# A four-layer graph network on one core: the first diagonal block kept in its slot, x loaded in pieces, row sums gathered on VectorE, twelve visits shared by layers 0 and 1

### Which function is being tuned?

```python
def layer0(h, A, W, b):
    A_hat = A + eye(n)
    d = A_hat.sum(axis=1) ** -0.5
    return (d[:, None] * A_hat * d[None, :]) @ h @ W.T + b
def layer1(h, A, ...):
    msg = relu(A @ h @ W_msg.T + b_msg)
    return gru_cell(msg, h, W_ih, W_hh, b_ih, b_hh)
def layer2(h, A, W_in, W_out):
    return message(h, A, W_in) + message(h, A.T, W_out)   # each A divided by its row sums
def layer3(x, A, alpha, W, b):
    A1 = alpha * A with (1 - alpha) added on the diagonal
    return relu((A1 / A1.sum(axis=1)) @ x @ W.T + b)
for layer in (layer0, layer1, layer2, layer3):
    h = maximum(layernorm(x), 0)
    x = x + layer(h, adj, ...)
```

### What does the change do?

Loads have two new kinds. A block of kind "keep", here (0, 0), is loaded and summed by TensorE (its sums go through `a_high` and `a_low`), and stays in its slot; its layer-0 visit, of kind "again", issues no load, and is the first of all products. Three blocks below the diagonal (`FULL`) are summed by ScalarE or VectorE from a load of their own. x comes in eight pieces, each some units before its rows are normalized. The row sums that TensorE made are taken out of PSUM by VectorE (`row_gather`) and no longer by ScalarE, and `rpart` holds three rows' sums at a time. The order of the sweep is new, and the blocks (0..5, 6) and (0..5, 7) are multiplied behind it, in visits that serve layer 0 and layer 1 at once; layers 1 and 2 share ten blocks and no longer fifteen. When no accumulator has rested for two units, the rule for choosing the one that leaves its bank now takes one that has rested less.

```diff
+SUM_ROWS = 3
...
+        self.summed = kind in ("both", "keep")
...
+KEEP = ((0, 0),)
+FULL = ((6, 5), (7, 5), (7, 6))
+HALF = 5
+TAIL_COLUMN = 4
+def sums_of(i):
+    return [Load("keep" if (i, j) in KEEP else "sum", i, j) for j in range(NG)
+            if j >= i or (i, j) in FULL]
 def sweep():
-    out = [Load("sum", 0, j) for j in range(NG)]
+    out = sums_of(0)
+    out = [*out[1:3], out[0], *out[3:]]
     def multiply(i, k):
-        out.append(Load("both" if i > k else "use", i, k, [L0]))
-    sums = [Load("sum", i, j) for i in range(1, NG) for j in range(i, NG)]
-    done, due = 0, LEAD
-    for k in range(NG - 2):
-        for n, i in enumerate([k + 1, *range(k + 1), *range(k + 2, NG)]):
-            rate = (NG - 1 - LEAD) / HALF if k == 0 and n < HALF else (NG - 1 - k - (n >= HALF)) / NG
-            while done < round(due - 1e-6):
-                out.append(sums[done])
-                done += 1
+        kind = "again" if (i, k) in KEEP else "both" if i > k and (i, k) not in FULL else "use"
+        out.append(Load(kind, i, k, [L0]))
+    sums = [x for i in range(1, NG) for x in sums_of(i)]
+    ends = [sum(len(sums_of(i)) for i in range(1, k + 2)) for k in range(NG - 1)]
+    done, due = 0, 0
+    def add_sums(until):
+        nonlocal done
+        while done < min(round(until - 1e-6), len(sums)):
+            out.append(sums[done])
+            done += 1
+    for k in range(TAIL_COLUMN):
+        for n, i in enumerate([k, k + 1, *range(k), *range(k + 2, NG)]):
             multiply(i, k)
+            if n < HALF:
+                rate = (ends[k] - due) / (HALF - n)
+            else:
+                rate = RATE[k]
             due += rate
-    multiply(7, 6)
-    out += sums[done:]
-    for i in range(6):
-        multiply(i, 6)
-    for i in range(6):
-        multiply(i, 7)
-    for i, k in ((6, 6), (6, 7), (7, 7)):
-        multiply(i, k)
+            add_sums(due)
+    for what in TAIL_ORDER.split():
+        if what == "s":
+            add_sums(done + 1)
+        else:
+            multiply(int(what[0]), int(what[1]))
+    assert done == len(sums), (done, len(sums), due)
     return out
+RATE = [0.8, 0.7, 0.7, 0.7]
+TAIL_ORDER = "54 s 64 s 74 04 s 14 s 24 s s s s 65 75 76 66 77 67 34 44 05 15 25 35 45 55"
...
-    use([L1], *((i, j) for j in range(NG) for i in range(2)))
+    for i in range(5, -1, -1):
+        use([L0, L1], (i, 7), (i, 6))
+    use([L1], *((i, j) for j in range(5, -1, -1) for i in range(2)))
     for i in range(2, NG):
-        use([L1], *((i, j) for j in range(max(i - 2, 0), NG)))
-        use([L1, L2], *((i, j) for j in range(i - 2)))
+        use([L1], *((i, j) for j in range(5 if i < 6 else 7, max(i - 4, -1), -1)))
+        use([L1, L2], *((i, j) for j in range(i - 3)))
     turn(7, *range(6))
-    use([L2], (7, 5), (6, 4), (6, 5))
...
+LAST = [[u for u, x in enumerate(LOADS) if x.summed and x.i == g and x.j >= g - 1] for g in range(NG)]
+COLUMN = [[u for u, x in enumerate(LOADS) if x.summed and x.j < x.i - 1 and x.j == k] for k in range(NG)]
+WITH = {g: next(f for f in range(NG) if LAST[f] == LAST[g]) for g in range(NG)}
+ROWS, COLUMNS = sorted(set(WITH.values()) - ({0} if not LAST[0] else set())), [k for k in range(NG) if COLUMN[k]]
+SUMMED = {g: max([*LAST[g], *(u for us in COLUMN for u in us if WITH[LOADS[u].i] == g)]) for g in ROWS}
+ADD_AT = {k: after(COLUMN[k][-1], 2) for k in COLUMNS}
+READ_AT = {g: max([after(SUMMED[g], 2) if g else SUMMED[g] + 3, *(ADD_AT[k] for k in COLUMNS if k < g - 1)]) for g in ROWS}
+SPREAD_AT = {g: after(next(u for u in SPLIT_UNITS if u >= READ_AT[g]), 1) if g else READ_AT[g] + 1 for g in ROWS}
+ROW_END = [1 + max(u for u, x in enumerate(LOADS) if x.kind in ("sum", "keep") and x.i == g) for g in range(NG)]
+SAVE_AT = [max(ROW_END[g], after(SPREAD_AT[WITH[g]], 1) if g else 0) for g in range(NG)]
...
-                    idle = [k for k in idle if held[k].last + BANK_REST < u]
+                    rest = max(n for n in range(BANK_REST + 1) if any(held[k].last + n < u for k in idle))
+                    idle = [k for k in idle if held[k].last + rest < u]
                     k = max(idle, key=lambda k: next(v for v in visits_of[k] if v >= u))
                     r = held.pop(k)
+                    r.needed = u
...
-ROW_HIGH_AT, ROW_LOW_AT = 2, 3
+ROW_HIGH_AT = [1, 2, 2, 2, 2, 3, 3, 3]
 ROW_NORM_AT = -5
-BIAS_AT = [SAVE_AT[g] + 8 for g in range(NG)]
+BIAS_AT = [SAVE_AT[g] + 3 for g in range(NG)]
 NORM_UNIT = [max(SAVE_AT[g] + ROW_NORM_AT, 4) for g in range(NG)]
+X_AHEAD, ROWS_UNIT, PARAMS_UNIT = 4, 12, SWEEP * 2 // 3
 DEGREES_AT = SWEEP + 4
-SPAN = {L0: 2, L1: 4, L2: 2, L2T: 2, L3: 2}
+SPAN = {L0: 2, L1: 5, L2: 2, L2T: 2, L3: 2}
...
-                read_out(sp, BEFORE[unit])
-                sp.dma_start(slot(unit), source).then_inc(landed[SLOT[unit]], 16)
-                if unit == 2:
-                    sp.dma_start(group(x, 0), x_in[:, 0:GB, :]).then_inc(x_loaded, 16)
-                if unit == 8:
-                    sp.dma_start(x[:, GB:, :], x_in[:, GB:, :]).then_inc(x_rest, 16)
-                if unit == 12:
+                if at.kind != "again":
+                    read_out(sp, BEFORE[unit])
+                    sp.dma_start(slot(unit), source).then_inc(landed[SLOT[unit]], 16)
+                for g in range(NG):
+                    if unit == max(NORM_UNIT[g] - X_AHEAD, 1):
+                        sp.dma_start(group(x, g), x_in[:, g * GB:(g + 1) * GB, :]).then_inc(x_loaded[g], 16)
+                if unit == ROWS_UNIT:
                     for r in range(2):
                         sp.dma_start(brow[:, r, :], rows[r:r + 1, :].partition_broadcast(P)).then_inc(rows_in, 16)
                     sp.dma_start(alpha_col[:, :], alpha.partition_broadcast(P)).then_inc(rows_in, 16)
-                if unit == SWEEP // 2:
+                if unit == PARAMS_UNIT:
...
+                if unit in KEPT:
+                    pool.wait_ge(dve_unit, SPLIT_NO[KEPT[unit]] + 1)
...
-            def row_copy(g):
-                act.wait_ge(row_done, g)
-                wait(act, row_spread, g - 1)
-                nc.scalar.copy(rrow, gates_ps[0:1, 0, :]).then_inc(row_copied, 1)
...
-                dve.wait_ge(column_done, k + 1)
-                wait(dve, row_spread, k + 1)
-                if k == 0:
+                dve.wait_ge(pe_unit, SPLIT_NO[COLUMN[k][-1]] + 1)
+                if k == COLUMNS[0]:
                     ins = nc.vector.tensor_copy(rsums, gates_ps[0:NG, 1, :])
                 else:
                     ins = nc.vector.tensor_tensor(rsums, rsums, gates_ps[0:NG, 1, :], ALU.add)
                 ins.then_inc(rows_added, 1)
+                dve.wait_ge(rows_added, COLUMNS.index(k) + 1)
+            def row_gather(g):
+                wait(dve, row_spread, ROWS.index(g))
+                if not LAST[g]:
+                    ins = nc.vector.tensor_copy(rrow, rsums)
+                    ins.then_inc(row_gathered, 1)
+                    return
+                dve.wait_ge(pe_unit, SPLIT_NO[LAST[g][-1]] + 1)
+                if g < 2:
+                    ins = nc.vector.tensor_copy(rrow, gates_ps[0:NG, 0, :])
+                else:
+                    ins = nc.vector.tensor_tensor(rrow, rsums, gates_ps[0:NG, 0, :], ALU.add)
+                ins.then_inc(row_gathered, 1)
...
-                pe.wait_ge(row_copied, g)
-                wait(pe, rows_added, g - 1)
+                pe.wait_ge(row_gathered, ROWS.index(g) + 1)
+                wait(pe, rows_saved, g)
                 for b in range(GB):
-                    here = out_ps[:, g * GB + b:g * GB + b + 1]
-                    last = nc.tensor.matmul(here, rrow[:, bass.ts(b, P)], ident[0:1, 0:1], start=True, stop=g == 1)
-                    if g > 1:
-                        last = nc.tensor.matmul(here, rsums[:, bass.ts(b, P)], ident[0:NG, g:g + 1],
-                                                start=False, stop=True)
+                    for f in (f for f in range(NG) if WITH[f] == g):
+                        last = nc.tensor.matmul(out_ps[:, f * GB + b:f * GB + b + 1], rrow[:, bass.ts(b, P)],
+                                                ident[0:NG, f:f + 1], start=True, stop=True)
...
-                final, start, stop = BOTH_END[at.i] == unit, True, True
-                if final:
-                    sums, ones = gates_ps[0:1, 0, :], pick[:, NG - 1:NG]
-                elif at.kind == "both":
-                    sums, ones = gates_ps[0:NG, 1, :], pick[:, NG - 1 - at.i:2 * NG - 1 - at.i]
-                    start, stop = unit == COLUMN[at.j][0], unit == COLUMN[at.j][-1]
-                if at.kind == "both":
-                    if final:
-                        wait(pe, row_copied, at.i - 1)
-                    elif start:
-                        wait(pe, rows_added, at.j)
+                if at.summed:
+                    ends, column = unit in LAST[at.i], at.j
+                    group_of = LAST[at.i] if ends else COLUMN[column]
```

(93 more changed lines are left out.)

24 lines of the change are left out of this document (10 added, 14 removed).

### What did one profiled run look like?

The page is one execution under the profiler, slowest core; times in us unless marked ns, Lnnn a source line. Parts: engine busy times, 40 slices in busy tenths (PEclk is TensorE's granted clock), DMA queues, the critical chain, the costliest instruction groups (busy, mean ns, idle before and its releaser), DMA issues.

```text
span 1160.8 us, 13037 instructions
## 1 busy us (share of the span) xinstructions
PE 1064.5 (92%) x4632; PEld 819.5 (71%) x4632; DVE 865.7 (75%) x996; ACT 717.8 (62%) x1108; POOL 159.3 (14%) x113
## 2 busy tenths in 40 slices
PE   0498899999987989999999999999999999999998
PEld 0255576666665766777777788877878888887776
DVE  4466867887999858766657898686766666659997
ACT  4676765567688947664555676665655555546553
POOL 1113012323355101000011111011010101001000
PEclk9998988999999999999999999999999999999999
DMA  9999996987476957665555798796968685859884
GB/s 386 398 421 408 355 363 272 346 302 290 182 258 250 350 193 254 248 232 209 217 211 205 283 357 325 288 349 228 362 216 328 242 318 210 322 206 342 306 328 153
DMA packets 47151, 334.09 MB, mean 288 GB/s; under 512 B 5360, under 2 KB 5616, under 8 KB 6896
## 3 DMA queue, kind: packets, MB, share of 16 engines
q1 hardware_dynamic: 47088, 333.28, 76.6%
HBM read 331.16 MB, written 2.10 MB: 287 GB/s over the span
## 4 chain that ended last, share of the span: by engine, by line
PE 64%; DVE 15%; issue 10%; ACT 4%; DMA 3%; POOL 3%; SPq 0%; DVEq 0%; ACTq 0%; POOLq 0%
PE acc L1052 35%; PE acc L1081 18%; DVE a_low L951 8%; ACT a_high L704 2%; DMA raw<-a_rows 2%; PE PB L989 2%; DMA early<-a_cols 2%; ACT a_high L708 1%; PE G L1073 1%; PE G L1068 1%; DVE stats L721 1%; POOL scale L553 1%; DVE x L861 1%; DVE rpart L945 1%; POOL raw L559 1%
## 5 line engine op out<-in xcount | busy, mean ns | idle before, releaser
L951 DVE TENSOR_TENSOR a_low<-raw,a_high 128x2048 fp32r<-128x2048 f32 x251 | 571.1, 2290 | 222.1 <-PE acc L1081 166.9
L1052 PE MATMUL acc<-a_high,h_high 128*128 128x512 f32 x1240 | 505.2, 407 | 53.2 <-ACT a_high L704 46.0
L708 ACT CAST a_high<-raw 128x2048 fp32r<-128x2048 f32 x207 | 393.4, 1911 | 246.9 <-PE acc L1081 221.0
L1052 PE MATMUL acc<-a_high,h_low 128*128 128x512 f32 x1240 | 491.0, 396 | 0.0
L1081 PE MATMUL acc<-a_low,h_high 128*128 128x512 f32 x1240 | 331.9, 395 | 23.2 <-DVE a_low L951 23.2
L1052 PEld LDWEIGHTS acc<-a_high,h_high 128*128 128x128 f32 x1240 | 236.2, 191 | 110.8 <-issue 46.3
L1081 PEld LDWEIGHTS acc<-a_low,h_high 128*128 128x128 f32 x1240 | 232.6, 190 | 86.7 <-DVE a_low L951 36.8
L1052 PEld LDWEIGHTS acc<-a_high,h_low 128*128 128x128 f32 x1240 | 236.8, 191 | 53.2 <-issue 5.3
L544 POOL TENSOR_TENSOR veps<-veps,mhalf 128x4 f32<-128x4 f32 x32 | 73.8, 2307 | 775.9 <-DVE veps L730 775.9
L704 ACT ACTIVATE a_high<-raw 128x512 fp32r<-128x512 f32 x176 | 108.5, 619 | 13.3 <-PE acc L1081 9.9
L951 DVE TENSOR_TENSOR a_low<-early,a_high 128x2048 fp32r<-128x2048 f32 x26 | 59.4, 2292 | 22.1 <-ACT a_high L704 13.7
(11 more groups left out here) (108 smaller groups left out, 657.4 us busy)
## 6 DMA issues: line engine op xcount, KB each, us to landing
raw<-a_rows SPq DMA_DIRECT2D x187, 1024.0 KB, 5.2
raw<-a_cols SPq DMA_DIRECT2D x86, 1024.0 KB, 6.1
early<-a_rows SPq DMA_DIRECT2D x26, 1024.0 KB, 6.6
early<-a_cols SPq DMA_DIRECT2D x14, 1024.0 KB, 15.4
out<-x SPq DMA_DIRECT2D x8, 256.0 KB, 6.5
x<-x_in SPq DMA_DIRECT2D x1, 1792.0 KB, 25.4
par<-params SPq DMA_DIRECT2D x1, 707.5 KB, 8.7
x<-x_in SPq DMA_DIRECT2D x1, 256.0 KB, 9.7
```

The source lines that it names most:

```text
L708: nc.scalar.copy(a_high[:, s % HIGH, :], slot(unit)).then_inc(act_unit, 1)
L951: nc.vector.tensor_tensor(a_low[:, s % LOW, :], slot(unit), a_high[:, s % HIGH, :].bitcast(F32), ALU.subtract).then_inc(dve_unit, 1)
L1052: nc.tensor.matmul(bank(r.bank), part[:, at.j * JB + b, :], a_high[:, s % HIGH, bass.ts(b, GC)], start=unit == r.first and b == 0 and part ...
```

### What were the times without the change?

| | before |
|---|---|
| median time, us | 1160.19 |
| profiled execution: its own time / its span, us | 1162.74 / 1160.8 |
| busy: TensorE / VectorE / ScalarE / GpSimd, us | 1064.5 / 865.7 / 717.8 / 159.3 |
| mean granted TensorE clock | 0.983 |
| bytes moved, MB (mean GB/s) | 334.09 (288) |
| share of the chain: TensorE / VectorE / DMA | 64% / 15% / 3% |

### Did it help?

The edit saved 4.4% of the run time.

The changed kernel takes 1109.17 us (median of four runs, 1108.78 to 1109.80) beside 1160.86 us of the kernel before: the ratio is 0.9555, with a 95% interval of 0.9537 to 0.9572. It is faster by 51.7 us; 20 us were forecast, with 1124 us as the lower end of the range. The profiled execution took 1108.95 us, its span is 1107.1 us.

The account below looks back on a forecast made before the run. Loads were taken to bound the first 50 us, and VectorE the passage from layer 0 to layer 1. Sum: 1160.2 - 7 - 7 - 3.4 - 4 + 2 = 1140.8 us, say 1140; range 1124 to 1153 us.

Parts of the forecast that it names:

- Its start and its waits: First stage: 7 us kept from an earlier first product, and 4 us from the sums' copy on VectorE and less waiting.
- the sums that TensorE is spared: Row sums: three blocks less and one more summed by TensorE, 16 matmuls of 224 saved, 3.4 us.
- The start: First 50 us: without the second load of (0, 0), products begin at 33 us instead of about 42; 7 us kept.
- The two terms of the forecast: Before the first product: 22 us of transfers and 11 us for the small steps behind them, giving 33 us.
- of the 9 us gained there 7 would be kept: After the first product: following blocks still come at the loads' pace, so 7 of 9 us remain.
- Less waiting in the sweep: Sweep: less waiting, together with moving the sums' copy from ScalarE to VectorE, saves 4 us.
- The passage from layer 0 to layer 1: From 330 to 390 us: twelve blocks split once spare VectorE 27.5 us; TensorE's 9.6 us idle shrinks, saving 7 us.
- accumulators of layer 1 that must be put by: Layer 1: accumulators that now open early must be put by and added again, costing 2 us more.
- The way in which the time was to end slower: Sweep and shared visits: loads pace the whole sweep and TensorE waits for accumulators to be emptied, 1166 us; slower: chance 0.05.

### Why was the forecast right in its direction and wrong in its size?

The change made the kernel 51.7 us faster where 20 were forecast. There is no single cause; the largest is the first stage, the sweep that sums the matrix and does layer 0. Its start and its waits were put at 7 + 4 us, and its parts, put back, cost 21.4 (18.3 + 3.1): with the block (0, 0) loaded a second time the changed kernel took 9.2 us more, with the old order of sums and products in the first four columns as well 18.3 us more, and with x in two loads 3.1 us more (this one not clear of the noise). Next come two rules of timing that the forecast never priced: on the kernel before, taking interrupted accumulators out of their banks only when the bank is needed gave 9.6 us, and starting the epilogues of layer 1 (the work that ends a row) five block visits apart and not four gave 4.4 us. The visits come last, with 6.7 us for putting back both their order and their separateness, where 7 were forecast. Together that is 42.1 us (18.3 + 3.1 + 9.6 + 4.4 + 6.7), if parts measured on two kernels may be added. The other 9.6 us are open: the sums gathered on VectorE, the three blocks no longer summed by TensorE (the forecast had 3.4 us for the sums that TensorE is spared), the new order of columns 4 and 5 and the new use of slots were not tried by themselves.

- The start. The forecast let the second load of (0, 0) hold back the first products of the kernel before until about 42 us, and put them at 33 us without it. They began at 33.01 us, but the mechanism was only in part the right one. In the kernel before the first product was (1, 0), at 41.56 us, before (0, 0) had landed at 46.2. With that load put back the first product began at 35.2 us, with the old order of sums and products too at 38.2: 2.2 of the 8.6 us belong to the block, 2.9 to the order, and 3.4 to what was not put back. The two terms of the forecast (22 us of transfers, 11 of small steps) were 26.7, with the summing, and 6.3 us in the trace; that their sum came out is partly luck. It went on to say that of the 9 us gained there 7 would be kept, since the loads pace what follows; this was the first step that failed. The lead grew, from 8.6 us at the first product's start to 12.2 after column 0 and 23.8 after column 3.
- The sweep. "Less waiting in the sweep", with the sums' move to VectorE, was put at 4 us. Columns 1 to 3 alone gave 11.6 us in the traces, and most of it is not less waiting: TensorE's idle time there fell from 10.1 to 8.8 us, its busy time from 112.9 to 102.7 for the same 408 large matmuls. These ran slower before, since TensorE's granted clock was 0.90 on average and then 0.97: up to 12.3 us (0.10 x 123.0) were lost to the lower of its two levels, 1.2 GHz for 2.4, against 3.3 (0.03 x 111.4). The page before shows digits of 9 and 8 in that stretch, and the forecast did not price them. With the old order and the reload put back the clock was 0.90 again: the same 434 matmuls took 121.6 us at 0.90 and, with the reload alone, 114.6 us at 0.96. The falls come beside waits. In the kernel before the clock fell at 100.6, 145.0 and 182.5 us, as waits of TensorE for `a_high` or `a_low` of 3.3, 2.7 and 2.3 us ended at 99.9, 143.9 and 182.9 (a fourth fall, at 107.4, has no such wait); the changed kernel has one fall there, at 131.1 us, behind a wait of 1.8 us. The Trainium skill, TensorE: Matmul & The Clock Gate, HAM oscillation, describes a kernel whose waits for the next operand send the engine back to the lower rate again and again, so that the work behind each wait starts cold. These traces agree; that the waits bring the clock down was not tested by itself.
- The passage from layer 0 to layer 1. The forecast took 7 us for it, from TensorE's idle time while VectorE was busy for 58.15 us of 60. Mechanism and size held: putting the old visits back cost 6.7 us, making the twelve shared visits apart 6.3, repeating VectorE's subtraction in them, which takes no load and no ScalarE, 11.1, and halving the subtraction in the old visits gave 8.7 us back. That TensorE's 28 products there (a product is one block in one layer) were 19.3 us faster in the trace is partly work of rows 6 and 7 that had been moved ahead of it.
- The accumulators and layers 1 to 3. The forecast charged 2 us for accumulators of layer 1 that must be put by (taken out of their bank, and added again), and gave nothing for the rest. This is the step that failed by its sign. Three such interruptions in layer 1 are new, but layer 0's fell from 25 to 19, and all together from 34 to 30. Above all it did not ask when the takes are made: 14.0 us came from two rules of timing, measured alone on the kernel before. Later takes gave 9.6 us; their rule, in `take_unit`, is not among the lines of the diff above. The wider spacing of layer 1's epilogues gave 4.4. In the kernel before ScalarE stood for 7.51 us at one early take, whose target VectorE had not yet freed, with three blocks' roundings behind it. The Trainium skill, PSUM — Partial Sum Buffer, Engine vs sequencer instructions, says that the queues of ScalarE and VectorE are strictly first in, first out; the trace agrees: nothing behind that take ran in the 7.51 us.
- The way in which the time was to end slower, with the loads pacing all of the sweep and TensorE waiting for banks in the shared visits, did not come about. In columns 1 to 3 the loads did fill the queues (a share of 1.02), but at 420 GB/s where they had moved 349 before, so there was more to gain than the forecast took.

### What carries over to other kernels?

Where an engine works in order, as ScalarE did here, a wait that it makes early for something that is needed late is paid by everything behind it; place a buffer's emptying by when the buffer is wanted, not by when it is full. Where the loads pace a stage, count what one load ahead of the first product does to every column behind it, and read the granted clock of the stage: here its falls cost up to 12.3 us beside 10.1 us of waits. Before a forecast names the load that holds up the first product, it should find that product in the trace. A forecast that prices only the named parts of a large change misses its small rules; here two of them gave 14 of 52 us.

### What did the runs show that had not been expected?

TensorE's first matmuls run at half rate though the columns of the granted clock have 1.00 there. In the changed kernel (TensorE's timeline: start, length, instruction, idle time ahead of it) they start 0.43 us apart until about 39 us, and 0.23 us apart from then on:

```profile
33.01 0.77 PE L1118 MATMUL acc<-a_high,h_high 128*128 128x512 f32 x1 [10.86 <-DVE h_low L842]
33.57 0.63 PE L1118 MATMUL acc<-a_high,h_low 128*128 128x512 f32 x1
34.00 0.63 PE L1118 MATMUL acc<-a_high,h_high 128*128 128x512 f32 x1
...
43.16 0.39 PE L1118 MATMUL acc<-a_high,h_high 128*128 128x512 f32 x1
43.39 0.39 PE L1118 MATMUL acc<-a_high,h_low 128*128 128x512 f32 x1
```

The kernel before shows the same at its first product, from 41.56 us on. The 1.00 is no measurement: the trace holds no record of the clock before 38.9 us (46.0 us in the kernel before), and a stretch without one is shown as 1.00. In the run with x in two loads the records begin at 17.9 us, and as many matmuls stand beside 0.50; from 33 to 38 us, first there, then in the changed kernel:

```profile
33.00:38.00 5.00, 5.00 (x12) 3.95 (x13) 1.51 (x1) 3.46 (x12) 0.00 (x0) 0.50 0.96 392
```

```profile
33.00:38.00 5.00, 4.99 (x12) 3.95 (x13) 1.38 (x1) 5.00 (x17) 0.76 (x1) 1.00 0.75 297
```

So the mean granted clocks of two whole runs are to be compared only where their records begin alike. The Trainium skill, TensorE: Matmul & The Clock Gate, Wait — 56ns, not 53.3ns?, gives 426.7 ns from start to start at 512 columns for a cold array, and the trace agrees; for a warm one it gives 215.7 ns, where these matmuls, each with a new weight load, are 0.23 us apart.
